# Grouping the value matmuls of an attention layer by four key tiles

## What was changed

The value matmuls of the preceding head are issued in two groups of four key tiles, behind the transposes of tile 3 and of tile 7, and not one key tile behind each tile. Their number, operands, order among themselves and waits stay as they are.

```diff
                     transposes(u, t)
                     if t == 1 and before >= 2:
                         back(pe, u - 2)
-                    if before >= 1:
-                        values(u - 1, 1 - parity, t)
+                    if before >= 1 and t % 4 == 3:
+                        for kt in range(t - 3, t + 1):
+                            values(u - 1, 1 - parity, kt)
```

## The program it belongs to

```python
x = _ln(src) * (1.0 + scale) + shift
q, k, v = ...                              # (B, 16, S, 16) each, from x @ Wq, Wk, Wv
scores = einsum('bhqd,bhkd->bhqk', q / sqrt(HEAD_DIM), k) + attention_bias
scores = where(src_mask, -inf, scores)
probs = softmax(scores, axis=-1)
ctx = einsum('bhqk,bhkd->bhqd', probs, v)
x = x + (ctx @ Wo + bo)
return x + _gelu2((_ln(x) * g2 + beta2) @ W1 + b1) @ W2 + b2
```

## Baseline

| what | number |
|---|---|
| time, median of 3 (lowest to highest) | 788.41 us (787.58 to 788.54) |
| the profiled execution's own time, and its span | 789.59 us, 787.8 us |
| 200 to 600 us: mean busy share of PE, DVE, ACT, POOL | 99%, 79%, 86%, 85% |
| 200 to 600 us: granted TensorE clock | 1.00 |
| one head: from one copy of raw_ctx (L522) at 409.38 to the next at 426.82 | 17.44 us |
| twelve heads: from that at 426.82 to that at 636.21 | 17.45 us each |
| ACT copy of one transposed bank (L671) | 595 ns |

### Profiler output for the unedited kernel

One profiled execution on the slowest core, in us unless ns is written; L12 is line 12 of the kernel. 1 busy time (PEld: TensorE's weight loads), 2 busy tenths in 40 slices (PEclk: granted clock), 3 DMA queues, 4 the chain that ended last, 5 costly groups with the idle time before them and its releaser, 6 DMA issues.

```text
span 787.8 us, 17167 instructions
## 1 busy us (share of the span) xinstructions
PE 724.3 (92%) x5608; PEld 507.3 (64%) x5640; DVE 566.5 (72%) x1013; ACT 585.7 (74%) x804; POOL 555.8 (71%) x284
## 2 busy tenths in 40 slices
PE   2858589999999999999999999999999998599997
PEld 1434456666666666666666666666666666579987
DVE  6884577787887777777777787878777877852241
ACT  2635288888888888888888888888888885693360
POOL 5080068988887889988879789878888857555270
PEclk9979799999999999999999999999999999899999
DMA  9966589888888888888998888888888860000101
GB/s 284 374 234 205 204 259 325 270 265 269 269 268 290 269 265 267 266 273 260 263 296 273 263 269 266 276 266 282 274 268 264 269 200 18 0 1 1 54 0 53
DMA packets 61722, 176.73 MB, mean 224 GB/s; under 512 B 7808, under 2 KB 18560, under 8 KB 61696
## 3 DMA queue, kind: packets, MB, share of 16 engines
q1 hardware_dynamic: 59584, 169.05, 67.3%
q10 hardware_dynamic: 1152, 4.19, 1.4%
q0 software_dynamic: 960, 3.15, 1.1%
HBM read 161.69 MB, written 14.68 MB: 224 GB/s over the span
## 4 chain that ended last, share of the span: by engine, by line
PE 80%; DVE 6%; DMA 5%; SPq 3%; ACT 3%; issue 2%; POOL 0%; DVEq 0%; ACTq 0%
PE banks L711 28%; PE banks L700 20%; PE banks L723 19%; PE banks L1108 6%; PE banks L1093 5%; DMA k_parts<-big 3%; SPq L284 2%; DMA q_parts<-big 2%; PE banks L697 1%; PE banks L529 1%; PE banks L1048 1%; DVE big L450 1%; DVE big L451 1%; DVE big L392 1%; DVE big L367 1%
## 5 line engine op out<-in xcount | busy, mean ns | idle before, releaser
L589 POOL TENSOR_TENSOR ring<-ring,neg_mask 128x1024 f32<-128x1024 f32 x224 | 475.1, 2155 | 149.5 <-DMA ring<-in_bias 125.3
L609 DVE CUSTOM_DVE_ANT_0 ring<-banks,ring 128x1024 f32<-128x1024 f32 x256 | 313.3, 1224 | 117.3 <-issue 98.8
L650 ACT ACTIVATE ring<-ring,neg_max 128x1024 f32<-128x1024 f32 x256 | 295.2, 1153 | 68.9 <-DVE neg_max L609 68.9
L711 PE MATMUL banks<-ident,ring 128*128 128x128 f32 x2048 | 267.5, 274 | 2.6 <-DVE big L625 1.6
L711 PEld LDWEIGHTS banks<-ident,ring 128*128 128x128 f32 x2048 | 239.5, 141 | 40.6 <-issue 3.1
L700 PE MATMUL banks<-k_st,q_st 128*128 128x512 f32 x512 | 191.4, 455 | 12.1 <-ACT big L338 7.4
L671 ACT ACTIVATE big<-banks 128x512 f32<-128x512 f32 x320 | 183.8, 595 | 19.0 <-PE banks L711 16.1
L723 PE MATMUL banks<-big,v_st 128*32 128x256 f32 x2048 | 162.5, 391 | 0.0
L700 PEld LDWEIGHTS banks<-k_st,q_st 128*128 128x128 f32 x512 | 79.5, 189 | 106.5 <-DVE neg_max L609 81.9
L625 DVE COPY big<-banks 128x512 f32<-128x512 f32 x192 | 131.7, 686 | 2.4 <-PE banks L711 2.4
L723 PEld LDWEIGHTS banks<-big,v_st 128*32 128x32 f32 x2048 | 41.9, 108 | 44.1 <-issue 42.6
(11 more groups left out here) (117 smaller groups left out, 541.6 us busy)
## 6 DMA issues: line engine op xcount, KB each, us to landing
ring<-in_bias SPq DMA_DIRECT2D x248, 512.0 KB, 4.5
q_st<-q_parts SPq DMA_DIRECT2D x64, 128.0 KB, 3.9
k_st<-k_parts SPq DMA_DIRECT2D x64, 128.0 KB, 4.3
k_parts<-big SPq DMA_DIRECT2D x24, 256.0 KB
ring<-in_bias ACTq DMA_DIRECT2D x8, 512.0 KB, 15.9
q_parts<-big SPq DMA_DIRECT2D x16, 256.0 KB
ctx_all<-in_x SPq DMA_DIRECT2D x2, 1024.0 KB, 9.9
big<-in_mask SPq DMA_DIRECT2D x2, 1024.0 KB, 22.0
```

The source lines that it names most:

```text
L589: pool.tensor_tensor(ring[:, t, :], ring[:, t, :], neg_mask[:, bass.ds(u // H, 1), t, :].rearrange("p o k -> p (o k)"), ALU.add).then_inc( ...
L609: nc.vector.tensor_tensor_reduce(out=ring[:, t, :], in0=banks[:, s:s + 2, :].rearrange("p b n -> p (b n)"), in1=ring[:, t, :], scale=-1.0, ...
L650: act.activation(ring[:, t, :], ring[:, t, :], ACT.Exp, scale=-1.0, bias=neg_max[:, parity, t:t + 1]).then_inc(probs_ready, 1)
L711: last = nc.tensor.transpose(banks[:, 4 + half, k * P:(k + 1) * P], ring[:, t, kt * P:(kt + 1) * P], ident[:, :])
```

## Timing with the edit

Slower: a run takes 1.3% more time than it did.

The changed kernel took 798.68 us (797.96 to 801.39, 4 runs), the kernel before 788.47 us beside it. The ratio is 1.0131, with a 95% interval of 1.0106 to 1.0155: slower by 10.2 us. The forecast was 804 us, with a range of 790 to 818.

What follows compares the result with a forecast made beforehand. The prediction took TensorE to bound the kernel where the change acts, VectorE following closely. A head of 18.0 us against 17.45, over 31 heads, gave about 17 us more: 804 us, range 790 to 818.

Steps and rivals of the forecast that it cites:

- TensorE is the limit before, and VectorE runs close behind it: Attention loop before the change: TensorE a closed row of 2.10 us a tile; VectorE's shift 1.22 us, its copy 0.69.
- Grouping saves starts: Value matmuls: each key tile after the first takes 0.43 us instead of 0.57, so four take about 1.86 instead of 2.28.
- The block starves the other engines: During four grouped key tiles, 1.86 us, TensorE gives other engines nothing; VectorE has one shift and one copy, then waits.
- The saving of 0.84 us per head: TensorE time that grouping the value matmuls was to take off each head: 0.84 us.
- A head goes from 17.45 to 18.0 us, 31 heads make 17 us: Attention heads with value matmuls: 18.0 us each against 17.45, about 17 us more over 31; chance of slower 0.82.
- The two halves: Each head, from scores behind one block to those behind the next: about 8.7 us, then 9.3 with the masked tile.
- VectorE's tile: VectorE's time per tile between blocks: 1.22 + 0.69 us and a gap of about 0.1, 2.0 us.
- TensorE's tile between blocks: TensorE's possible time per tile between blocks of value matmuls: 0.56 + 0.97 = 1.53 us.
- It might have ended at 762 us: Other engines use up their backlog during the block, TensorE stays the limit: 31 x 0.84 = 26 us off; faster 0.13.

## Afterwards

### Why the prediction was right

The main cause: TensorE works in the order of its program, and the scores of the next tile now stand behind a block of four key tiles of 1.86 us. VectorE runs out of work in the block and waits for these scores 1.9 to 2.1 us, twice a head, and ScalarE's chain of exponentials and copies starts late. Grouping alone took the kernel from 788.5 to 798.7 us. With the next scores put in front of the blocks (and VectorE's wait for the finished values behind its first shift), the same blocks of four gave 772.2 us, and VectorE's 2.13 us of idle time behind a block became 0.16. That is 26.5 us less, and 29 us by the ratios, as the kernel before took 791.0 us beside this one. Two small parts of it have other causes. VectorE's wait, moved alone, gave 2.1 us. And the new order saves TensorE some time of its own: in the ungrouped kernel, where it is turned at all eight tiles of a head, the time went from 791.0 to 780.5 us, 0.04 us a tile in the trace; the grouped kernel has two such places in a head, where the rows show 0.10 and 0.01 us, by estimate 3 us in all. The rest, by estimate more than 20 us, is the price of holding the scores back behind a block.

- *TensorE is the limit before, and VectorE runs close behind it.* Right. TensorE was 99% busy, in a row of 2.10 us a tile. The trace names VectorE's shift as what ends the 0.41 us of idle time ahead of most of the scores' weight loads, but that isn't the limit: by the program the scores of a tile wait only for the shift of two tiles earlier, which had ended 2.1 us before (404.08 against 406.18), and scores whose weight loads began 0.06 and 0.23 us after a shift's end (410.45, 412.77) followed their value matmuls in the same 0.57 us. With the change it is 94% busy, and waits for copies and exponentials, up to 0.5 us at its matmuls and 0.9 at its weight loads.
- *Grouping saves starts: a block is 1.86 us and not 2.28.* Right to the hundredth: the scores behind a block follow 1.86 us after its start. The Trainium skill has a rule that bears on it: "TensorEngine Tiling (Array Packing)", section "Key Properties" under "Tiling Modes", says that TensorE drains when the tiling mode is changed. The trace is in line with it, no more: the value matmuls are the only ones that use four column groups (128*32 in the rows), and a key tile among transposes and scores took 0.57 us, one among other key tiles 0.43. What of the 0.14 us is the drain, no run here shows.
- *The block starves the other engines, and that costs more than the starts save.* Right, and shown by moving the scores, with VectorE's wait accounted for by itself. The saving of 0.84 us per head was real, but the chain from the scores behind a block over the shift, the exponentials and ScalarE's copies to the next block is longer than TensorE's own work in that stretch. It came to 9.11 us behind tile 3, where the masked scores come first and ScalarE has tile 5's two copies, and to 8.5 to 8.6 us behind tile 7.
- *A head goes from 17.45 to 18.0 us, 31 heads make 17 us.* The sign was right, the size too large. (17 us on top of 788.4 us are 805; the forecast said 804.) A head went to 17.68 us, 0.23 to 0.24 us more; the 29 of them between the first copy of raw_ctx and the last head's make 7.0 us. Another 1.87 us came at one place that the sum did not name: in the last head, which has no head behind it, TensorE waits for ScalarE's copies, the single key tiles had stood where it waits, and the block stands after the waits. Together that is the 8.8 us by which the attention grew in the trace. The two halves were forecast as 8.7 and 9.3 us and measured as 8.5 to 8.6 and 9.1. Two terms that went into them can be checked, and both were too large. VectorE's tile was put at 1.22 + 0.69 us and a gap of 0.1, 2.0 us; where it has work queued, it takes 1.75 us, as the copy and the next shift start before the one ahead of them has ended (shift 415.21, copy 416.36, shift 416.96). TensorE's tile between blocks was put at 0.56 + 0.97 = 1.53 us, and where it doesn't wait it takes 0.58 + 0.79 = 1.37 us (scores 414.34, transposes 414.92, scores 415.71). The 0.97 us belonged to transposes that value matmuls follow. How much of the excess comes from each of them was not tried.
- *It might have ended at 762 us, if the other engines used up their backlog in the block.* They had too little: VectorE's last copy ended 0.94 us after the start of a block of 1.86 us. With the next scores in front of the blocks they do have work there, and the time was 772 us, not 762: after a block the copies then wait up to 1.6 us for the first transposes.

Two other suspects are small. The chain of waits that the trace works out puts 13% of the span on GpSimd, but from 200 to 600 us none of the shift's listed waits names GpSimd. In the whole trace 10 do, 8.2 us in all and all of them in its first 150 us, against 5 waits and 3.6 us before. And VectorE's wait for the finished values, moved by itself, gave 2.1 us (796.6), and 1.6 us of the attention in the trace.

The Trainium skill's "Perfetto Trace Analysis", section "Matmul Optimizations", advises back-to-back batches of matmuls, since TensorE's power follows its use. Here the granted clock was 1.00 in the loop with and without the batches, so there was nothing to win there, and grouping alone made the kernel 1.3% slower.

### What to carry to other kernels

Before matmuls are grouped on an engine that works in program order, look at which instruction behind the group another engine is waiting for, and issue that one first: the same blocks of four key tiles cost 1.3% with the next scores behind them and saved 1.1% with the scores in front. Here a saving on the busiest engine counted only as far as the other engines had work queued for the length of the group; what they have is read from the idle time in front of their first instruction behind it. The waits of the last pass through a loop deserve their own look, since work that fills them there is free until it is moved: here that was 1.87 us of the 8.8.

### What the hardware showed that was not expected

The order of three kinds of matmul on TensorE has a price of its own, with no wait for another engine behind it as far as the rows show. Scores, transposes and values in this order took 0.56 + 0.97 + 0.57 = 2.10 us a tile; scores, values and transposes took 0.64 + 0.57 + 0.85 = 2.06 us. Over a whole head it was 17.14 us against 17.45, and for the kernel 780.5 us against 791.0 (VectorE's wait for the finished values was moved with it). Which of the transitions gains it, and why, the rows don't show.
